# Twelve row buffers in the edge passes, smaller target chunks, and a first mixture with router, ranks, plan, unit widths and rounding rearranged

## The chip, the cores and the metric

One core of one Trainium2 chip runs one program. The metric is device time in microseconds of a whole execution. Beside the times there is one execution taken by the hardware profiler, whose trace gives every instruction's start and duration and the clock granted to TensorE.

## The reference

625 nodes with rows of 768, 20000 edges sorted by target. Four layers, each a graph part and a feed-forward part added to x:

```python
# layer 0, graph part: two GATv2 passes (8 heads of 96, then 1 head of 768)
e      = leaky_relu(fs[src] + fd[dst], 0.2)          # fs = x @ Ws + bs, fd = x @ Wd + bd
logits = einsum('ehd,hd->eh', e, attn)
alpha  = softmax over the edges of one target
out    = segment_sum(alpha * fs[src], dst)
# layer 0, feed-forward part: the first mixture, 8 experts, 2 of them per node
top_p, top_i = top_k(softmax(x @ router_w + router_b), 2)
h   = gelu(x @ w1[e] + b1[e])                        # 3072 wide
out = out + combine[:, e] * (h @ w2[e] + b2[e])      # for the chosen experts
# layer 1: two GAT passes, a gated layer with quantised weights
# layer 2: a normalised graph sum, a mixture of 6 experts (96 wide), 2 per node
# layer 3: two GAT passes, a mixture of 8 single-matrix experts, 2 per node
```

## The kernel before

The five engines (TensorE "PE", VectorE "DVE", ScalarE "ACT", GpSimd "POOL" and SyncE "SP", which issues plain loads and stores) have a program each, written out in order; semaphores join them. Nodes are held as T = 5 row tiles of R = 125. The program runs through sorting the edges, the linear layers, an attention pass and so on, one stage after another; the order of the work on each engine is that of the code.

*Edge passes (first_edges, second_edges).* The edges are cut into ES = 161 tiles of up to 128, each for one block of targets. For a tile, POOL gathers the source rows (`gathers`, L663) into one of EU = 8 row buffers `gs`; ACT copies them to PSUM (L1251 in the second pass); DVE builds a one-hot of the targets (L1660) from a "spread" copy of the target numbers, of which SP loads CH = 16 tiles at a time (`spread_targets`, L494, 512 KB each, two buffers); PE adds the target rows to the sources in PSUM by a product with it (L817); DVE weighs the sum (`weigh`, L1721) and finishes the logit (`finish`, L1728), and POOL scatters the tile's logits to memory (`scatter`, L676). POOL's loop is `gathers(i)`, then `scatter(i - 6)`: gathers run six tiles ahead. In the second pass there is one head, so a tile's row is 776 wide and its logit is one number.

*First mixture.* After the attention, LayerNorm rows `XN` arrive tile by tile. PE turns them (`transpose_rows`, L833), then multiplies all tiles with the router (`route`, L923: 30 products of two passes). DVE finds the two best experts (`route` on DVE, `picks`), PE counts for each row how many rows ahead of it chose the same expert (`ranks`, L958 and L961), and DVE works out the place of each row in expert-sorted "units" of TU = 256 slots (`make_plan`; `slots`, L2005). POOL scatters rows to the slots (L712), and SP loads a unit's rows. Meanwhile the gates weight the experts' biases, which are added to X (`mix_bias`, L939 and L1956).

A unit belongs to one expert. For each of NG = 12 groups of 256 hidden columns PE makes the first product (L991, L993) and the second of the group before (L1012 to L1022), each as a sum of a rounded part and a remainder: ACT rounds the weights (L1321, L1326), DVE subtracts to get the remainder (L2043, L2048); the hidden values are summed by DVE (L2056), go through Gelu on ACT (L1340), are rounded by DVE (L2067) and split (L2069, L2070). A unit with many empty slots is worked with 128 or 192 columns in place of 256: PE reads the number of empty eighths and branches to one of three copies of the code. Here the eight units are 128, 128, 192, 256, 192, 256, 192 and 192 wide.

SP waits for the ends of sections (`s_sec`) and then issues loads for later stages, among them `router(n)`, the router weights of mixture n.

## Time and profile before

| | us |
|---|---|
| median of 3 runs | 3496.84 (3494.66 to 3498.88) |
| profiled execution | 3497.12 |
| its span, first to last instruction | 3495.3 |
| mean granted clock of TensorE, share of full | 0.882 |
| first edge pass | 162 to 674 |
| second edge pass | 895.6 to 1386.5 |
| attention's end, router, ranks, plan, row scatter | 1386.5 to 1533.4 |
| first mixture, eight units | 1533.4 to 2296 |
| the rest (layers 1 to 3) | 2296 to 3495.3 |
| period of a group in a unit of 128, 192, 256 columns | 6.02, 6.91, 8.32 |

Times in the trace count from the first instruction. In rows of groups, "idle before" is the time that the engine stood ahead of these instructions, and behind it what ended most of it.

### The profile page before, as it was taken

Reading aid. Unit: us, or ns where it says so; the run is one execution under the profiler, and the core shown is the slowest. Engines: PE = TensorE matmul, PEld = TensorE weight load, DVE = VectorE, ACT = ScalarE, POOL = GpSimd, SP = SyncE. Lnnn points to the kernel's source line nnn. Section 1 sums busy time; section 2 is a strip of 40 time slices with the busy share of each in tenths; the row PEclk is TensorE's granted clock in tenths of the full one; section 3 lists DMA queues with packets and bytes.
Section 4 is the critical chain, followed back from the end, with each engine's and each line's share of the span. In section 5 each row is a group of like instructions: output and inputs, shape, how many; then the busy total and the mean of one; then the engine's idle time right before and its main releaser. Section 6 shows DMA issues by size and latency. Waiting matters only on the chain.

```text
span 3495.3 us, 38430 instructions
## 1 busy us (share of the span) xinstructions
PE 2735.3 (78%) x11874; PEld 1954.5 (56%) x11874; DVE 2170.3 (62%) x5194; ACT 1353.8 (39%) x2276; POOL 721.8 (21%) x756
## 2 busy tenths in 40 slices
PE   6877777687766654668899999968884888887998
PEld 3422222274322222457899999945743454656998
DVE  7788888893444433569877877856746234665332
ACT  5855555460222222136655656624512010534110
POOL 2056666400466665110000000020000000000000
PEclk9899999898877777769999999978896989996999
DMA  9745554532455554057765646640001011001220
GB/s 304 254 124 142 140 146 136 132 87 99 128 142 142 146 144 105 9 181 264 241 210 193 232 164 235 218 163 1 14 0 43 1 42 68 1 14 44 93 81 22
DMA packets 95207, 428.64 MB, mean 123 GB/s; under 512 B 27061, under 2 KB 27317, under 8 KB 89812
## 3 DMA queue, kind: packets, MB, share of 16 engines
q1 hardware_dynamic: 49690, 263.43, 22.7%
q0 software_dynamic: 45296, 162.38, 16.6%
q8 instruction: 125, 2.05, 0.2%
q14 instruction: 96, 0.79, 0.1%
HBM read 375.28 MB, written 50.44 MB: 122 GB/s over the span
## 4 chain that ended last, share of the span: by engine, by line
PE 56%; DVE 15%; issue 12%; POOL 6%; ACT 5%; DMA 4%; another core or an unknown queue 0%; SPq 0%; ACTq 0%; POOLq 0%; DVEq 0%
PE PS L849 10%; PE PS L1094 7%; PE PS L991 6%; PE PS L896 5%; PE PS L799 4%; POOL WB L663 3%; PE PS L993 3%; PE PS L796 3%; POOL logits L676 2%; DVE W L1769 2%; PE PS L1012 1%; PE PS L882 1%; PE PS L1014 1%; PE PS L1013 1%; DVE w1s L2043 1%
## 5 line engine op out<-in xcount | busy, mean ns | idle before, releaser
L817 PE MATMUL PS<-O,WB 125*128 x644 | 300.3, 616 | 176.1 <-DVE WB L1660 93.1
L991 PE MATMUL PS<-urowsT,w1s 128*128 128x384 f32 (+2 forms) x1164 | 368.5, 380 | 56.7 <-issue 31.9
L849 PE MATMUL PS<-WB,XT 128*125 128x384 f32 (+1 forms) x1120 | 383.7, 504 | 23.4 <-DMA WB<-in_L_gnn_Wos 12.9
L676 POOL DMA_INDIRECT logits<-lgr,key x322 | 318.6, 989 | 276.4 <-DVE lgr L1688 116.0
L663 POOL DMA_INDIRECT WB<-src_rows,idx x322 | 311.6, 968 | 309.3 <-DVE idf L1601 113.7
L817 PEld LDWEIGHTS PS<-O,WB 125*128 125x128 f32 x644 | 139.4, 234 | 336.4 <-issue 305.3
L1721 DVE SCALAR_TENSOR_TENSOR WB<-PS,WB 128x776 f32<-128x776 f32 x161 | 155.5, 966 | 273.5 <-remote 156.2
L849 PEld LDWEIGHTS PS<-WB,XT 128*125 128x125 f32 x1120 | 212.4, 191 | 187.5 <-issue 34.1
L896 PE MATMUL PS<-F,PT 125*125 125x96 f32 (+3 forms) x1500 | 293.9, 349 | 18.2 <-ACT PT L1285 8.2
L993 PE MATMUL PS<-urowsT,w1s 128*128 128x192 f32 (+2 forms) x1164 | 304.2, 261 | 0.0
L1251 ACT COPY PS<-WB 128x776 f32<-128x776 f32 x161 | 130.3, 809 | 439.4 <-DVE lgr L1728 146.4
L991 PEld LDWEIGHTS PS<-urowsT,w1s 128*128 128x128 f32 x1164 | 230.2, 198 | 82.1 <-issue 58.4
L896 PEld LDWEIGHTS PS<-F,PT 125*125 125x125 f32 x1500 | 231.9, 203 | 60.3 <-issue 17.4
L1094 PE MATMUL PS<-w3s,XT 128*128 128x384 f32 x1440 | 254.7, 339 | 11.1 <-DVE w3s L2136 11.1
L1094 PEld LDWEIGHTS PS<-w3s,XT 128*128 128x128 f32 x1440 | 254.5, 189 | 12.2 <-issue 12.2
L647 POOL TENSOR_TENSOR rstd<-var,mhalf 125x1 f32<-125x1 f32 x50 | 38.1, 763 | 1009.6 <-DVE var L1494 1009.6
L993 PEld LDWEIGHTS PS<-urowsT,w1s 128*128 128x128 f32 x1164 | 233.4, 201 | 0.0
L796 PE MATMUL PS<-O,WB 125*128 x322 | 150.4, 549 | 90.0 <-issue 74.8
L1965 DVE SCALAR_TENSOR_TENSOR X<-PS,comb,X 125x768 f32<-125x768 f32 x70 | 71.2, 1017 | 222.5 <-PE PS L1094 167.6
L2048 DVE TENSOR_TENSOR w2s<-PB,w2s 128x1536 fp32r<-128x1536 f32 x97 | 170.3, 1756 | 41.0 <-ACT w2s L1326 41.0
L882 PE MATMUL PS<-ident,W 125*125 125x125 f32 x650 | 113.8, 313 | 92.0 <-ACT W L1279 63.6
L2043 DVE TENSOR_TENSOR w1s<-XN,w1s 128x1536 fp32r<-128x1536 f32 x98 | 171.6, 1751 | 0.0
(342 smaller groups left out, 5289.7 us busy)
## 6 DMA issues: line engine op xcount, KB each, us to landing
XN<-in_L_ffn_w SPq DMA_DIRECT2D x98, 769.0 KB, 4.4
PB<-in_L_ffn_w SPq DMA_DIRECT2D x97, 768.0 KB, 5.5
logits<-NEG SPq DMA_DIRECT2D x8, 1367.2 KB
WB<-logits SPq DMA_DIRECT2D x5, 2187.5 KB
WB<-targets SPq DMA_DIRECT2D x20, 512.0 KB
slot_rows<-NEG POOLq DMA_DIRECT2D x13, 768.0 KB, 59.9
slot_outs<-NEG POOLq DMA_DIRECT2D x12, 768.0 KB, 91.2
C<-in_L_ffn_expert_w SPq DMA_DIRECT2D x8, 1152.0 KB, 5.4
```

Of the source, the lines that this page charges most:

```text
L663: pool.indirect_dma_start(out=gs[u], out_offset=None, in_=src_rows, in_offset=bass.IndirectOffsetOnAxis(ap=source[:, i:i + 1], axis=0)).th ...
L676: pool.indirect_dma_start(out=table, out_offset=bass.IndirectOffsetOnAxis(ap=key[:, i:i + 1], axis=0), in_=lgr[:, i % EU, 0:HEADS[g]["h"]] ...
L796: pe.matmul(zA, ohT[i % 2], O[0:R, bass.ds(c, 1), 0:HA].rearrange("p o n -> p (o n)"), start=False, stop=True, skip_group_check=True).then ...
L817: mm = pe.matmul(zw[i % 4][:, half, :], ohT[i % 2], O[0:R, bass.ds(c, 1), half * (GW // 2):(half + 1) * (GW // 2)] .rearrange("p o n -> p ...
L849: mm = pe.matmul(PS[0:R, 4 + g % 4, 0:hw], XT[:, k, t * R:(t + 1) * R], w[:, k, half * hw:(half + 1) * hw], start=(k == 0), stop=(k == kc ...
L896: mm = pe.matmul(PS[0:R, bank, 0:cw], PT[0:R, s % 2, b, :], F[0:R, b, col:col + cw], start=(b == 0), stop=(b == T - 1))
L991: pe.matmul(both(q % 2, columns), w1s[:, g % 2, 0, w:w + P], urowsT2[:, :, k * TU:k * TU + columns], start=k == 0, stop=False)
L993: mm = pe.matmul(PS[:, q % 2, 0:columns], w1s[:, g % 2, 1, w:w + P], urowsT2[:, 0, k * TU:k * TU + columns], start=False, stop=k == KD - 1)
L1094: mm = pe.matmul(PS[:, 4 + 2 * ((MB3 + d) % 2) + half, 0:384], XT2[:, a, k, t * R:t * R + P], w3s[:, 2 * u + k // 3, b, col:col + 384], st ...
L1721: dve.scalar_tensor_tensor(out=halves(gs[u]), in0=zw[i % 4], scalar=0.0, in1=halves(attx), op0=ALU.max, op1=ALU.mult, accum_out=dots[:, u, ...
L2043: dve.tensor_tensor(w1s[:, g % 2, 1, :], uw1[g % 2][:, 0:G1 - FC], w1s[:, g % 2, 0, :].bitcast(F32), ALU.subtract).then_inc(s_lo1, 1)
L2048: dve.tensor_tensor(w2s[:, g % 2, 1, :], uw2[g % 2], w2s[:, g % 2, 0, :].bitcast(F32), ALU.subtract).then_inc(s_lo2, 1)
```

## The change

- EU is 12. POOL's lead is `AHEAD = (6, EU - 2)`: six tiles in the first pass as before, ten in the second. `finish` waits for the scatter twelve tiles back instead of eight.
- CH is 8: 21 loads of 256 KB per pass instead of 11 of 512 KB, in another buffer.
- `route` on PE takes one tile and is called one tile behind the transposes, in all three mixtures.
- `ranks` makes three products instead of 20: DVE first adds up the choices of the tiles ahead (`above`).
- `make_plan` is called in DVE's `route`, before the gates; its last part (empty eighths) goes to `plan_empty`, which runs after the bias sums and now ends with a class of width, 0 for 192 columns, 1 for 128, 2 for 256.
- PE branches on the class, with the 192-column code first, the 128-column code in the inner and the 256-column code in the outer alternative.
- The hidden values are rounded by ACT right after their Gelu, which also takes over the wait for the buffer; DVE only splits them.
- SP loads `router(1)` after section 2 instead of 5 and `router(2)` after section 6, ahead of that section's other loads, instead of after section 7.

```diff
@@ constants
-EU = 8
-CH = 16
+EU = 12
+CH = 8
@@ SP
             sp.wait_ge(s_sec, 2)
+            router(1)
             params(2)
...
             sp.wait_ge(s_sec, 5)
-            router(1)
...
             sp.wait_ge(s_sec, 6)
+            router(2)
             params(6)
             linear_weights(7)
             linear_weights(8)
             params(7)
             sp.wait_ge(s_sec, 7)
-            router(2)
@@ POOL, edges(g)
-            LAG = 6
+            AHEAD = (6, EU - 2)
...
-                for i in range(ES + LAG):
+                ahead = AHEAD[g]
+                for i in range(ES + ahead):
                     if i < ES:
                         gathers(i)
...
-                    if i >= LAG:
-                        scatter(i - LAG, g)
+                    if i >= ahead:
+                        scatter(i - ahead, g)
@@ PE, transpose_rows(n, src, then=None)
+                    if then and t:
+                        then(t - 1)
+                if then:
+                    then(T - 1)
@@ PE, ranks
-                for t in range(T):
-                    for b in range(t + 1):
-                        pe.matmul(PS[0:R, 5, t * 8:(t + 1) * 8], before[:] if b == t else ones[0:R, 0:R],
-                                  pick[:, 2, b, :], start=(b == 0), stop=(b == t))
-                for t in range(T):
-                    mm = pe.matmul(PS[:, 6, 0:8], ones[0:R, :], pick[:, 2, t, :], start=(t == 0), stop=(t == T - 1))
-                mm.then_inc(s_rank, 1)
+                pe.matmul(PS[0:R, 5, 0:8 * T], before[:], pick[:, 2].rearrange("p t e -> p (t e)"),
+                          start=True, stop=False)
+                pe.matmul(PS[0:R, 5, 0:8 * T], ones[0:R, 0:R], above[:, 0:T].rearrange("p t e -> p (t e)"),
+                          start=False, stop=True)
+                pe.matmul(PS[:, 6, 0:8], ones[0:R, :], above[:, T], start=True, stop=True).then_inc(s_rank, 1)
@@ PE, unit
-                    with pe.If(eighths > 1):
-                        with pe.If(eighths > 3):
+                    with pe.If(width < 2):
+                        with pe.If(width < 1):
+                            groups(u, 3 * TU // 4)
+                        with pe.Else():
                             groups(u, TU // 2)
-                        with pe.Else():
-                            groups(u, 3 * TU // 4)
                     with pe.Else():
                         groups(u, TU)
@@ ACT, hidden(u, g)
+                    wait(act, s_ub, u * NG + g - 1)
                     for c in range(FC):
...
                         act.activation(part, part, ACT.Gelu).then_inc(s_ug, 1)
+                        act.wait_ge(s_ug, n + 1)
+                        large = hid2[:, g % 2, c, 0:384].rearrange("p (b n) -> p b n", b=2)[:, :, 0:P]
+                        act.copy(large, part.rearrange("p (b n) -> p b n", b=2)).then_inc(s_hh, 1)
@@ DVE, finish (second pass)
-                    wait(dve, s_alt[u % 2], 16 * (i // 2 - 3))
+                    wait(dve, s_alt[i % 2], 16 * ((i - EU) // 2 + 1))
@@ DVE, route and picks
                 if n == 0:
                     picks()
+                    make_plan()
                 dve.wait_ge(s_gex, n + 1)
...
+                for t in range(T):
+                    ins = dve.tensor_tensor(above[:, t + 1], above[:, t], pick[:, 2, t], ALU.add)
@@ DVE, split_hidden(u, g)
-                    wait(dve, s_ub, u * NG + g - 1)
...
-                        dve.wait_ge(s_ug, n + 1)
...
-                        dve.tensor_copy(large, rows_in).then_inc(s_hh, 1)
```

Where it moves instructions, the programs read as follows.

POOL at the start of the second edge pass, before (L663 gathers source rows, L676 scatters logits):

```order
L663 DMA WB<-src_rows,idx 128x776 x7
L676 DMA logits<-lgr,key 390753x1
L663 DMA WB<-src_rows,idx 128x776
L676 DMA logits<-lgr,key 390753x1
L663 DMA WB<-src_rows,idx 128x776
```

The same place after the change:

```order
L663 DMA WB<-src_rows,idx 128x776 x11
L676 DMA logits<-lgr,key 390753x1
L663 DMA WB<-src_rows,idx 128x776
L676 DMA logits<-lgr,key 390753x1
L663 DMA WB<-src_rows,idx 128x776
```

Eleven gathers instead of seven stand ahead of the first scatter; at the end of the pass eleven scatters instead of seven follow the last gather.

PE from the first mixture's transposes to its ranks, before (L833 turns rows, L923 is the router, L958 and L961 are the ranks):

```order
L833 MATMUL PS<-ident,XN 128x125 x30
L923 MATMUL PS<-rw,XT 125x8 x30
L958 MATMUL PS<-pick,before 125x8
L958 MATMUL PS<-pick,ones 125x8
L958 MATMUL PS<-pick,before 125x8
L958 MATMUL PS<-pick,ones 125x8 x2
L958 MATMUL PS<-pick,before 125x8
L958 MATMUL PS<-pick,ones 125x8 x3
L958 MATMUL PS<-pick,before 125x8
L958 MATMUL PS<-pick,ones 125x8 x4
L958 MATMUL PS<-pick,before 125x8
L961 MATMUL PS<-pick,ones 128x8 x5
```

The same place after the change (L834 turns rows, L927 is the router, L961 to L965 the ranks):

```order
L834 MATMUL PS<-ident,XN 128x125 x12
L927 MATMUL PS<-rw,XT 125x8 x6
L834 MATMUL PS<-ident,XN 128x125 x6
L927 MATMUL PS<-rw,XT 125x8 x6
L834 MATMUL PS<-ident,XN 128x125 x6
L927 MATMUL PS<-rw,XT 125x8 x6
L834 MATMUL PS<-ident,XN 128x125 x6
L927 MATMUL PS<-rw,XT 125x8 x12
L961 MATMUL PS<-pick,before 125x40
L963 MATMUL PS<-tiles_above,ones 125x40
L965 MATMUL PS<-tiles_above,ones 128x8
```

The router's products of three tiles stand between transposes, those of two behind the last; three products take the place of twenty.

ACT in one group of the first mixture, before (L1333 adds the bias, L1340 is Gelu, L1321 and L1326 round weights):

```order
L1333 ACTIVATE F<-PS,b1c 128x256 x2
L1340 ACTIVATE F<-F 128x256 x2
L1321 CAST w1s<-XN 128x1536
L1326 CAST w2s<-PB 128x1536
L1333 ACTIVATE F<-PS,b1c 128x256 x2
```

The same place after the change (L1342 is Gelu, L1345 rounds hidden values):

```order
L1333 ACTIVATE F<-PS,b1c 128x256 x2
L1342 ACTIVATE F<-F 128x256
L1345 CAST hid<-F 128x2x128
L1342 ACTIVATE F<-F 128x256
L1345 CAST hid<-F 128x2x128
L1321 CAST w1s<-XN 128x1536
L1326 CAST w2s<-PB 128x1536
```

Two roundings that stood on DVE as L2067 now stand between the Gelus and the rounding of the weights.

## Rows read from the trace of the kernel before

**Rows 1.** Windows: stretch, its length, busy time per engine, clock, DMA share, GB/s.
```profile
895.60:1386.50 490.90, 305.01 (x659) 141.90 (x657) 203.53 (x648) 130.32 (x161) 315.43 (x322) 0.76 0.54 142
```

**Rows 2.** Groups of the second edge stage: count, busy, mean ns, idle before.
```profile
L676 POOL DMA_INDIRECT logits<-lgr,key x161 | 158.9, 987 | 126.7 <-issue 57.7 <-DVE lgr L1728 56.2 <-DMA logits<-lgr,key 12.9
L663 POOL DMA_INDIRECT WB<-src_rows,idx x161 | 156.6, 973 | 146.5 <-DVE O L1640 97.8 <-issue 48.1 <-DMA logits<-lgr,key 0.6
L1721 DVE SCALAR_TENSOR_TENSOR WB<-PS,WB 128x776 f32<-128x776 f32 x161 | 155.5, 966 | 273.5 <-remote 156.2 <-PE PS L817 78.2 <-issue 37.6
```

**Rows 3.** Timeline around tiles 52 to 57: start, duration, engine, operation, [idle].
```profile
1050.91 1.56 PE L817 MATMUL PS<-O,WB 125*128 x4 [1.16 <-ACT PS L1251]
...
1058.65 0.98 POOL L663 DMA_INDIRECT WB<-src_rows,idx  x1 [0.30 <-issue]
1061.11 0.97 DVE L1721 SCALAR_TENSOR_TENSOR WB<-PS,WB 128x776 f32<-128x776 f32 x1 [7.88 <-remote]
...
1062.63 0.98 POOL L676 DMA_INDIRECT logits<-lgr,key  x1 [3.00 <-issue]
```

**Rows 4.** Timeline of GpSimd where the second edge stage begins.
```profile
910.26 1.00 POOL L676 DMA_INDIRECT logits<-lgr,key  x1 [5.82 <-DVE lgr L1728]
```

**Rows 5.** Chain of waits where the first edge stage begins.
```profile
165.04 8.42 DMA WB<-targets
```

**Rows 6.** Chain of waits from the first router to the first unit.
```profile
1473.21 12.41 PE PS L923 x60
...
1489.58 6.47 PE PS L958 x30
1496.05 2.15 PE PS L961 x10
...
1502.10 0.18 DVE slots L2005
...
1516.65 12.39 DMA slot_rows<-XN,slots
...
1533.44 2.84 PE PS L973 x12
```

**Rows 7.** Timeline of VectorE after the slots are known.
```profile
1504.67 0.16 DVE L2014 TENSOR_SCALAR plan<-plan 128x8 f32<-128x8 f32 x1
...
1511.16 1.82 DVE L1956 TENSOR_TENSOR X<-PS,X 125x768 f32<-125x768 f32 x2
...
1523.00 2.62 DVE L2027 MEMSET PS<- 128x3072 f32 x1 [0.59 <-issue]
```

**Rows 8.** Timeline of one group in a 128-wide unit.
```profile
1572.37 0.75 DVE L2056 TENSOR_TENSOR F<-PS,F 128x256 f32<-128x256 f32 x2
1572.82 0.75 ACT L1340 ACTIVATE F<-F 128x256 f32<-128x256 f32 x2 [1.79 <-DVE F L2056]
...
1573.34 0.29 DVE L2067 CAST hid<-F 128x256 fp32r<-128x256 f32 x1 [0.22 <-ACT F L1340]
...
1573.48 1.46 ACT L1321 CAST w1s<-XN 128x1536 fp32r<-128x1536 f32 x1
...
1575.05 1.75 DVE L2043 TENSOR_TENSOR w1s<-XN,w1s 128x1536 fp32r<-128x1536 f32 x1
```

**Rows 9.** Chain of waits at the branches of 192-wide units, first and last of five pieces.
```profile
1707.89 1.85 issue
...
2202.54 3.40 issue
```

**Rows 10.** Windows just after the branch of a 192-wide unit.
```profile
1709.00:1716.00 7.00, 6.26 (x23) 6.29 (x24) 4.43 (x6) 2.54 (x3) 0.00 (x0) 0.51 0.52 166
1716.00:1723.00 7.00, 7.00 (x46) 7.00 (x46) 5.41 (x10) 4.53 (x6) 0.00 (x0) 1.00 0.31 98
```

**Rows 11.** Chain of waits at the second router.
```profile
2805.89 0.60 SPq L506
...
2809.92 8.16 issue
```

More of the change, by code:

```diff
@@ L209, in build @@
         place_of = sb("place_of", [R, T, 8])
+        above = sb("tiles_above", [R, T + 1, 8])
         slotf = sb("slotf", [R, 2, T])
@@ L259, in build @@
         ohT = [WB[0:R, (EU + 1) * GW + P * b:(EU + 1) * GW + P * (b + 1)] for b in range(2)]
-        spread_ids = [WB[:, (EU + 1) * GW + 2 * P + 1024 * b:(EU + 1) * GW + 2 * P + 1024 * (b + 1)].bitcast(F16)
-                      for b in range(2)]
+        spread_ids = [PTz[:, CH * P // 2 * b:CH * P // 2 * (b + 1)].bitcast(F16) for b in range(2)]
         ltile = WB[0:R, 0:10000].rearrange("p (u n h) -> p u n h", u=2, h=8)
@@ L821, in second_edges, with transpose_rows @@
                     c, then = then, block(i + 2) if i + 2 < ES else None
-            def transpose_rows(n, src):
+            def transpose_rows(n, src, then=None):
                 per = TR_CHUNKS[n] // 2
@@ L914, in attend, with route @@
                 sum_up(units - 1)
-            def route(n, m):
+            def route(n, m, t):
                 e = N_EXP[n]
                 pe.wait_ge(s_rw, 48 * (n + 1))
-                for t in range(T):
-                    pe.wait_ge(s_trc, 2 * T * m + 2 * t + 2)
-                    for k in range(KD):
-                        mm = pe.matmul(PS[0:R, 4, t * 8:t * 8 + e], XT[:, k, t * R:(t + 1) * R], rw[:, k, 0:e],
-                                       start=(k == 0), stop=(k == KD - 1))
-                mm.then_inc(s_rtp, 1)
+                pe.wait_ge(s_trc, 2 * T * m + 2 * t + 2)
+                for k in range(KD):
+                    mm = pe.matmul(PS[0:R, 4, t * 8:t * 8 + e], XT[:, k, t * R:(t + 1) * R], rw[:, k, 0:e],
+                                   start=(k == 0), stop=(k == KD - 1))
+                if t == T - 1:
+                    mm.then_inc(s_rtp, 1)
             def mix_bias(n):
@@ L1983, in make_plan @@
                 units, start, end = plan[:, 0, :], plan[:, 1, :], plan[:, 2, :]
-                left, last = plan[:, 3, :], plan[:, 4, :]
+                last = plan[:, 4, :]
                 link(dve.tensor_scalar(units, PS[:, 6, 0:8], 0.5, None, ALU.is_gt))
@@ L2012, in make_plan, with plan_empty @@
                 dve.tensor_copy(nunits[:], plan[:, 2, 7:8]).then_inc(s_plan, 1)
+            def plan_empty():
+                units, end, left, last = plan[:, 0, :], plan[:, 2, :], plan[:, 3, :], plan[:, 4, :]
                 link(dve.tensor_scalar(last, last, ROUND, None, ALU.add))
@@ L2028, in plan_empty @@
                 link(dve.tensor_scalar(paired[:], emptyf[:], 1.5, None, ALU.is_gt))
-                dve.tensor_copy(empty[:], emptyf[:]).then_inc(s_plan, 1)
+                scratch = uexpf[:, 0:NU]
+                link(dve.tensor_scalar(scratch, emptyf[:], 1.5, 2.0, ALU.is_lt, ALU.mult))
+                link(dve.scalar_tensor_tensor(out=emptyf[:], in0=emptyf[:], scalar=3.5, in1=scratch,
+                                              op0=ALU.is_gt, op1=ALU.add))
+                dve.tensor_copy(widths[:], emptyf[:]).then_inc(s_plan, 1)
             def mixture0():
@@ L2248, in _ @@
             dve.memset(ones[:], 1.0)
+            dve.memset(above[:, 0], 0.0)
             dve.wait_ge(s_idx, 48)
```

28 lines of the change are left out of this document (13 added, 15 removed).

## The prediction, made before the changed kernel ran

> **What bounds the kernel now.** I read the windows by stage first, to see which engine is full where. The largest stage that the change touches is the second pass over the 161 edge tiles: 490.9 us, with no engine full: TensorE busy 305 us at a granted clock of 0.76, VectorE 204, ScalarE 130, GpSimd 315 [rows 1]. The groups of that stage explain the gap. GpSimd issues a gather (L663, 973 ns) and a scatter (L676, 987 ns) per tile, 161 of each, and stands 0.30 us ahead of each, as the bracket of a GpSimd row that waits for nothing shows [rows 2, 3]. 158.9 + 156.6 + 322 x 0.30 = 412 us is therefore the least time in which GpSimd can issue the stage, and the stage lasts 79 us more. Of the idle time in the row of L663, 97.8 us lie ahead of the stage; inside it the waits are those of the scatters.
>
> Why GpSimd stalls is in the row of VectorE's weighing: 156.2 us of its idle time in 33 waits ended by something that the profile cannot name ("remote") [rows 2]. The timeline shows one of them. TensorE's product for a tile starts at 1050.91 and takes 1.56 us; VectorE weighs that tile only at 1061.11, after 7.88 us of idleness. Meanwhile GpSimd goes on issuing until 1059.63, stands for 3.00 us because the next scatter needs the logits of this late tile, and resumes at 1062.63 [rows 3]. The pattern returns some 20 times, about every 24.5 us, two late tiles each time, and VectorE always goes on around or shortly after the moment at which GpSimd has used up its lead of six gathers. 20 x 3 us, 5.8 us at the start, where GpSimd waits for the first logits [rows 4], and some 10 us at the end make the 79.
>
> Next the chain of waits, for serial pieces: the first edge stage starts behind one load of spread targets, 8.42 us [rows 5]; the router, the ranks and the plan make a chain from 1473.21 to the first unit of the mixture at 1533.44 [rows 6]. Last the first mixture (767 us, eight units of twelve groups). In a 128-wide unit VectorE runs without a gap and the period is 6.02 us; in wider ones TensorE is full, 7.00 of 7.00 us [rows 8, 10].
>
> **The change part by part.** The profiled execution takes 3497.1 us, 1.8 us more than its span and 0.3 more than the median of the runs; the sum is made against it.
>
> *Second edge stage, 12 buffers, gathers 10 ahead.* At the start eleven gathers (13.9 us at 1.26) stand before the first scatter instead of seven, so most of the 5.8 us wait goes: -5. For the stalls I take the rows literally: the late result comes when GpSimd stops. Then each late spell gets four tiles longer (4 x 2.56 = 10.3 us), GpSimd still runs dry and stands about 3 us, but there are fewer spells. With 10.3 us added to 24.5 there are 14 instead of 20 in the stage: 6 x 3 = 18 us. Four more tiles of backlog must also be worked off, at 2.56 - 1.57 = 1 us gained per tile; at 1.57 us each that is some 10 tiles, 16 us more, and leaves 9 or 10 spells: 10.5 x 3 = 32 us. With the start that is -23 to -37; I take -30. The bounds are -5 (the spells stay as many) and -66 (none is left; the tail stays). No row shows a lead other than six in this stage, so this is the least certain term.
>
> A rule of the Trainium skill speaks against the reading that GpSimd holds VectorE up. "SBUF — State Buffer", section "Who interferes with whom", says that a VectorE instruction with at most one SBUF input and outside the two-port modes doesn't contend with GpSimd. The weighing L1721 reads PSUM and one SBUF row, so by the rule its lateness has another cause and need not grow with GpSimd's run; the stage would then give the -66 instead of -30. The trace bears the rule out only in that the weighing runs at its usual 0.97 us once it starts.
>
> *Chunks of 8 tiles instead of 16.* The first two loads are half as large. The wait is 8.42 us [rows 5]; it can't shrink by more than half, and TensorE is busy with masks for most of it. -2.5 (bounds 0 and -4.2). The 10 further loads fall 24 us apart and are asked for a chunk ahead: nothing.
>
> *Router products per turned tile.* At the first router 60 passes take 12.41 us after the last transpose [rows 6], 2.5 us per tile. Rows of tiles 0 to 2 arrive some 8 us apart, so their products go into TensorE's idle time; products of two tiles remain behind the transposes: -4.9. At the second router all rows come in a burst and TensorE is busy from the first transpose to the last product; the chain shows 8.16 us of "issue", which is the products themselves [rows 11]. Another order of the same work gives nothing there, and the third router is alike: 0. So the early load of the second router's weights is worth nothing either. The third router's three loads now stand ahead of a linear layer's weights on SyncE: +1, from the 0.60 us of such an issue [rows 11] (bounds 0 and 1.8).
>
> *Ranks in three products.* 40 passes take 6.47 + 2.15 us [rows 6]; six remain, 1.8 us with their latency, and VectorE gets five linked additions ahead of them, 1.0 us: -5.8.
>
> *Plan ahead of the gates.* The slots no longer change place with the gates in time alone: before, the gates filled the wait for the ranks, so they cost nothing; now they follow the plan (2.9 us) and delay only the bias product. Slots: 1502.10 - 4.9 - 5.8 = 1491.4. The scatters of rows (the last one lands 12.39 us after 1516.65) move with them, and rows would be in place at 1522.7 instead of 1533.4 [rows 6]. But the part from 1504.67 to 1511.16 is now behind the bias sums, ahead of the memsets [rows 7]: the gates end near 1497, twenty bias products of 0.64 us and the last sum bring 1513.5, + 6.5 + memsets with their gaps 4.1 + five small operations 1.0 = 1525.2. That wait takes the place of the rows': the unit starts at 1525.4, -8 (bounds -5 and -10.7).
>
> *Rounding on ScalarE.* Before, in a 128-wide unit, the weight cast L1321 starts 1.11 us after the sum (1572.37 to 1573.48) and VectorE's L2043, at 1575.05, starts just as that cast ends and just as VectorE is free [rows 8]. Now ScalarE does Gelu, copy, Gelu, copy, each waiting for the one before: two copies of about 0.36 and the latencies put L1321 0.9 us later, L2043 with it, while VectorE saves 2 x 0.29 that it can't use. +0.9 x 24 groups = +21 (bounds -14, where VectorE's saving counts, and +26). In wider units TensorE hides it; the new loop of 6.9 us is about as long as TensorE's 6.91 in a 192-wide one: +3 (0 to +66, if nothing hides it).
>
> *Branches.* At the starts of the four 192-wide units the chain holds five pieces in which TensorE waits for nothing but its own sequencer, from 1.85 to 3.40 us, 13.6 in sum [rows 9]; it is in the jump to that code. In the stretch after it the clock stands at 0.51 and then at 1.00 [rows 10], that is 1.2 and 2.4 GHz: 12 us more over four units, of which I count half. Now that code falls through; its jump at the end gets longer by 1 us and the two narrow units get a jump at their start, mostly under VectorE's work: -13.6 - 6 + 4 + 1 = -15 to -18; I take -18 (bounds 0 and -23).
>
> Sum: -30 - 2.5 - 8 + 1 + 21 + 3 - 18 = -33.5, 3497.1 - 33.5 = 3463.6; in the median of runs **3463 us**, own range 3448 to 3478 (12 either way from the edge term, the rest from the mixture's).
>
> **Rivals.** (A) The late results have a length of their own and a lead of ten covers them: stage -66, total -70, **3427**. For it: GpSimd stops 3 us only, so little more lead would do. Against: the release follows GpSimd's stop nearly each time. (B) The spells come as often as before and GpSimd loses the same in each: stage -5, **3488**. For it: nothing in the rows says what starts a spell; against: a longer spell alone spaces them. (C) Slower: rounding on ScalarE is not hidden in the wider units. Each of their 72 groups may lose up to 0.92 us, 66 in all: **3529**. It decides from 0.55 us a group on, where it eats the rest of the gain and 7 us more. Against: TensorE full there, and ScalarE works only 4.53 of 7.00 us there [rows 10]. (D) The idle time at a 192-wide start isn't the jump's, and moving the branch does nothing: **3481**.
>
> **Numbers.** Forecast 0.42, A 0.20, B 0.20, D 0.10, C 0.06, another loss 0.02. The runs of before lie between 3494.66 and 3498.88, so about 0.2%, 7 us, can be told from no change. B lies at that edge and is halved: faster 0.42 + 0.20 + 0.10 + 0.10 = 0.82, same 0.11, slower 0.07. The range runs from A to B, each with a few us of the smaller terms' bounds, 3424 to 3492.
>
> **What would show it.** Second edge stage: 14 to 9 "remote" spells, each some 10 us longer, length near 460; under A near 425, GpSimd without gaps; under B near 486. First unit at 1525 relative to the end of the second attention as now, VectorE's last small operation ahead of it. Period of a 128-wide group 6.9 us, ScalarE waiting for itself. No gap of over 2 us at the first 192-column product. Wrong would be above all the number of spells.

## The result and the profile after

The changed kernel takes 3506.05 us, the median of 12 runs (3500.81 to 3511.02), beside 3493.32 us of the kernel before (13 runs): the ratio is 1.0034 [1.0025, 1.0043], so it is slower by about 0.3%, 12 us. The forecast was 3463. The profiled execution takes 3509.95 us, its span is 3508.2 us and the mean granted clock 0.877, against 3497.12, 3495.3 and 0.882. The forecast's sum was -33.5 us, the traces differ by +12.8, so 46 us are to be found.

Where the two traces drift apart, in us from the first instruction:

| place | before | after | difference so far |
|---|---|---|---|
| first edge pass, last scatter | 674.7 | 671.1 | -3.6 |
| second edge pass, first gather | 895.6 | 890.8 | -4.8 |
| second edge pass, last scatter | 1386.5 | 1386.1 | -0.4 |
| first hidden sum of the first mixture | 1544.9 | 1534.4 | -10.5 |
| last hidden sum of the first mixture | 2293.2 | 2289.9 | -3.3 |
| second router, first transpose | 2806.7 | 2803.15 | -3.6 |
| second router, last product | 2818.0 | 2820.9 | +2.9 |
| eighth linear layer (number 7), first product | 2945.2 | 2951.2 | +6.0 |
| third router, first transpose | 3182.8 | 3191.4 | +8.6 |
| third router, last product | 3197.8 | 3210.2 | +12.4 |
| end of the span | 3495.3 | 3508.2 | +12.9 |

The second edge pass, which was to give 30 us, lost 4.4; the two later routers, which were to give nothing, lost 10.2. The parts between go much as forecast in sum.

**Second edge pass.** The window of the stage in the kernel after (stretch, length, busy time per engine, clock, DMA share, GB/s) answers to [rows 1]:

```profile
890.80:1386.10 495.30, 304.66 (x659) 140.62 (x657) 203.23 (x648) 130.33 (x161) 315.25 (x322) 0.74 0.53 141
```

All engines are as busy as before, the clock is 0.74 instead of 0.76, and the stage is 495.3 us long. The groups in it answer to [rows 2]:

```profile
L676 POOL DMA_INDIRECT logits<-lgr,key x161 | 158.8, 987 | 129.9 <-DVE lgr L1733 65.8 <-issue 50.9 <-DMA logits<-lgr,key 13.2
L663 POOL DMA_INDIRECT WB<-src_rows,idx x161 | 156.4, 972 | 148.5 <-DVE O L1645 98.4 <-issue 48.9 <-DMA logits<-lgr,key 1.2
L1726 DVE SCALAR_TENSOR_TENSOR WB<-PS,WB 128x776 f32<-128x776 f32 x161 | 155.5, 966 | 277.9 <-remote 162.0 <-PE PS L818 89.8 <-issue 24.6
```

VectorE still stands 162.0 us for the unnamed signal, in 30 waits (before 156.2 in 33), and GpSimd still stands 129.9 us ahead of scatters (126.7). GpSimd's rows at the start of the stage show that the lead does what it should there, as [rows 4] has it for before:

```profile
890.81 1.18 POOL L663 DMA_INDIRECT WB<-src_rows,idx  x1 [98.37 <-DVE O L1645]
...
904.97 1.03 POOL L676 DMA_INDIRECT logits<-lgr,key  x1 [0.31 <-issue]
```

Eleven gathers stand ahead of the first scatter, and the 5.82 us of waiting are gone. Nor do rows come late any more. ScalarE's waits for gathered rows, before and then after (total us, times, longest), nearly vanish:

```profile
ACT PS L1251 <- DMA WB<-src_rows,idx: 130.4, 75, 8.6
ACT PS L1251 <- DMA WB<-src_rows,idx: 19.2, 12, 3.1
```

ScalarE now copies the median tile 17.1 us after its gather was issued, where it was 5.1 us before. Yet the stage is no shorter, as other waits take the place of these. The timeline of a late tile answers to [rows 3]:

```profile
929.75 1.91 PE L818 MATMUL PS<-O,WB 125*128 x5
...
938.69 0.97 POOL L663 DMA_INDIRECT WB<-src_rows,idx  x1 [0.30 <-issue]
942.29 0.97 DVE L1726 SCALAR_TENSOR_TENSOR WB<-PS,WB 128x776 f32<-128x776 f32 x1 [6.44 <-remote]
...
943.81 0.98 POOL L676 DMA_INDIRECT logits<-lgr,key  x1 [4.15 <-DVE lgr L1733]
```

TensorE's product of this tile is done at 931.7 (the profile models where products end), and VectorE begins to weigh it at 942.29, after 6.44 us in which nothing named is missing. The weighing waits for TensorE's semaphore alone, and the trace has its update only at 942.27: it is the signal that comes late. GpSimd issues its last gather at 938.69 and then stands 4.15 us for the logits of the late tile. The first five such spells come every 24 us or so, as before. GpSimd had only 8.0 us of issuing left when the product was done (before, in [rows 3], 7.2 us, from 1052.47 to 1059.63), although its gathers were ten tiles ahead: its loop pairs gather i + 10 with scatter i, so it stops when it runs out of finished logits. The four tiles more of lead lie in the buffers as rows that ScalarE has not taken yet, and not as finished logits.

Over the whole stage, let a spell be a run of tiles that VectorE weighs more than 2 us after the end of their product. There are 16 spells with 53 late tiles, and 20 with 56 before. From the end of the product that is held longest to GpSimd's stop it is 8.1 us in the median spell, and 7.2 before.

**From the first router to the end of the first unit's first products.** The chain of waits of the kernel after, with rows that answer to [rows 5] (first row) and [rows 6]:

```profile
165.19 6.73 DMA PT<-targets
...
1471.17 2.32 PE PS L927 x12
1473.49 1.35 PE PS L834 x6
1474.84 4.86 PE PS L927 x24
...
1484.65 0.64 PE PS L961 x2
1485.29 0.42 PE PS L963 x2
1485.71 0.39 PE PS L965 x2
...
1489.62 0.20 DVE slotf L2012
...
1518.67 2.63 DVE PS L2037
...
1522.92 2.83 PE PS L976 x12
```

The load of the chunk, the first row, is 1.7 us shorter. Only two tiles' products, 24 passes in 4.86 us, stand behind the last transposes; the ranks' products last 1.45 us, and the last step of the slots begins at 1489.62 instead of 1502.10. The rows' landing (12.39 us in [rows 6]) has left the chain; the gates, bias products and VectorE's plan and memsets stand in it instead, as forecast, and the unit begins at 1522.92 instead of 1533.44.

**First mixture.** The timeline of ScalarE in a group of a 128-wide unit answers to [rows 8]:

```profile
1572.97 0.42 ACT L1342 ACTIVATE F<-F 128x256 f32<-128x256 f32 x1 [1.85 <-DVE F L2070]
1573.42 0.41 ACT L1345 CAST hid<-F 128x256 fp32r<-128x256 f32 x1
1573.73 0.41 ACT L1342 ACTIVATE F<-F 128x256 f32<-128x256 f32 x1
1574.18 0.41 ACT L1345 CAST hid<-F 128x256 fp32r<-128x256 f32 x1
1574.49 1.47 ACT L1321 CAST w1s<-XN 128x1536 fp32r<-128x1536 f32 x1
...
1579.92 0.42 ACT L1342 ACTIVATE F<-F 128x256 f32<-128x256 f32 x1 [1.85 <-DVE F L2070]
```

The weight cast L1321 starts 1.52 us after the Gelu instead of 0.66, and the next group follows after 6.95 us (forecast 6.9; before 6.02). What the loop costs VectorE stands in its groups for the mixture (window 1530 to 2300), where the last column is its idle time:

```profile
L2080 DVE TENSOR_TENSOR hid<-F,hid 128x256 fp32r<-128x256 f32 x192 | 81.7, 425 | 73.0 <-ACT hid L1345 73.0
L2056 DVE COPY b1c<-XN 128x2 f32<-128x2 f32 x97 | 16.4, 169 | 76.3 <-ACT w1s L1321 76.3
```

73.0 us of waiting for the copy on ScalarE and 76.3 us for the weight cast behind it. Length of the units, from the first hidden sum of one to that of the next, in us:

| unit, width | 0, 128 | 1, 128 | 2, 192 | 3, 256 | 4, 192 | 5, 256 | 6, 192 | 7, 192 |
|---|---|---|---|---|---|---|---|---|
| before | 80.2 | 79.4 | 93.1 | 107.9 | 91.3 | 107.6 | 95.8 | 93.1 |
| after | 92.3 | 90.4 | 90.2 | 104.5 | 88.5 | 110.9 | 90.4 | 88.3 |

That is +23.1 in the 128-wide units, -15.9 in the 192-wide ones and nothing in the others, in sum +7.2, where the forecast had +24 for the rounding and -18 for the branches.

**Second and third router.** Windows of the two routers after, and then before:

```profile
2803.10:2821.00 17.90, 17.68 (x90) 17.39 (x90) 2.40 (x6) 5.72 (x11) 0.03 (x1) 0.54 0.70 199
3191.40:3210.20 18.80, 18.61 (x90) 18.51 (x90) 2.46 (x7) 4.73 (x10) 0.04 (x1) 0.50 0.33 126
```

```profile
2806.70:2818.10 11.40, 11.32 (x90) 11.10 (x90) 2.32 (x5) 5.14 (x11) 0.00 (x0) 0.87 0.91 261
3182.80:3197.80 15.00, 14.92 (x90) 14.82 (x90) 2.35 (x5) 4.36 (x10) 0.00 (x0) 0.64 0.45 162
```

The same 90 passes, with TensorE busy without a gap in all four, take 17.7 us instead of 11.3 and 18.8 instead of 15.0. The granted clock is the difference: 0.54 for 0.87, and 0.50 for 0.64. In TensorE's timeline after, the pieces read:

```profile
2803.15 1.50 PE L834 MATMUL PS<-ident,XN 125*128 125x125 f32 x12 [3.36 <-DVE XN L1511]
2804.72 2.66 PE L927 MATMUL PS<-rw,XT 128*125 128x6 f32 x12
2807.23 1.49 PE L834 MATMUL PS<-ident,XN 125*128 125x125 f32 x6
2808.52 2.53 PE L927 MATMUL PS<-rw,XT 128*125 128x6 f32 x12
```

Twelve passes of products take 2.53 us, 0.21 us each. The trace's records of the granted clock have it at full until 2815.09 before, near the end of the router; now it falls to half, 1.2 GHz, at 2804.65, as the first products begin, and stays there.

### The profile page after: what moved, and what is told of

Same layout as the page of the kernel before. It is cut to its first block, busy times and chain, and to the rows that moved or that the text cites. A ratio compares the mean times of both kernels' runs of the same rounds, so it can differ in the third digit from the quotient of the medians.

```text
span 3508.2 us, 38411 instructions
## 1 busy us (share of the span) xinstructions
PE 2741.0 (78%) x11840; PEld 1956.1 (56%) x11840; DVE 2118.5 (60%) x5010; ACT 1416.0 (40%) x2468; POOL 721.7 (21%) x756
## 4 chain that ended last, share of the span: by engine, by line
PE 52%; DVE 18%; issue 11%; ACT 10%; POOL 3%; DMA 3%; another core or an unknown queue 2%; SPq 0%; ACTq 0%; DVEq 0%; POOLq 0%
PE PS L854 11%; PE PS L1097 7%; PE PS L901 6%; PE PS L818 4%; PE PS L800 4%; DVE w1s L2057 3%; DVE w2s L2062 3%; ACT w1s L1321 3%; PE PS L994 3%; PE PS L797 3%; PE PS L887 2%; POOL WB L663 2%; ACT F L1342 2%; PE PS L996 1%
## 5 line engine op out<-in xcount | busy, mean ns | idle before, releaser
L663 POOL DMA_INDIRECT WB<-src_rows,idx x322 | 311.5, 967 | 311.0 <-DVE idf L1606 113.6
L676 POOL DMA_INDIRECT logits<-lgr,key x322 | 318.5, 989 | 276.2 <-DVE lgr L1693 108.5
L1726 DVE SCALAR_TENSOR_TENSOR WB<-PS,WB 128x776 f32<-128x776 f32 x161 | 155.5, 966 | 277.9 <-remote 162.0
L901 PEld LDWEIGHTS PS<-F,PT 125*125 125x125 f32 x1500 | 232.6, 204 | 60.6 <-issue 17.8
L887 PE MATMUL PS<-ident,W 125*125 125x125 f32 x650 | 113.5, 312 | 93.1 <-ACT W L1279 63.8
L1234 ACT COPY PS<-WB 128x392 f32<-128x392 f32 x161 | 78.8, 489 | 235.1 <-PE PS L789 224.2
```

The source lines that it names most:

```text
L663: pool.indirect_dma_start(out=gs[u], out_offset=None, in_=src_rows, in_offset=bass.IndirectOffsetOnAxis(ap=source[:, i:i + 1], axis=0)).th ...
L676: pool.indirect_dma_start(out=table, out_offset=bass.IndirectOffsetOnAxis(ap=key[:, i:i + 1], axis=0), in_=lgr[:, i % EU, 0:HEADS[g]["h"]] ...
L887: tr = pe.transpose(PSz[0:R, 1024 * (1 + s % 2) + b * P:1024 * (1 + s % 2) + b * P + R], src[:, b * R:(b + 1) * R], ident[0:R, 0:R])
L901: mm = pe.matmul(PS[0:R, bank, 0:cw], PT[0:R, s % 2, b, :], F[0:R, b, col:col + cw], start=(b == 0), stop=(b == T - 1))
L1726: dve.scalar_tensor_tensor(out=halves(gs[u]), in0=zw[i % 4], scalar=0.0, in1=halves(attx), op0=ALU.max, op1=ALU.mult, accum_out=dots[:, u, ...
```

## The experiments

Unless it is said otherwise the edit is made in the changed kernel. In the diffs - and + stand for it and the experiment.

**Lead of six.** The twelve buffers stay, the gathers run six ahead as before.

```
-            AHEAD = (6, EU - 2)
+            AHEAD = (6, 6)
```

> The changed kernel with gathers six tiles ahead in the second edge stage instead of ten; twelve buffers stay. Theory: a late spell is ended by a pause of GpSimd and begins some 10 us after GpSimd has resumed, and how far GpSimd runs on during it is set by the logits that are finished and not yet scattered, not by the lead of the gathers. Then the stage stays at 488 to 497 us with some 20 spells of about 24 us, and the whole at 3503 to 3509. Rival 1: the lead of ten does harm of its own (larger backlog), and six gives the 491 of before, less the 5 us lost at the start: the whole up to 5 us shorter. Rival 2: the lead is worth something that another part hides: 10 us or more longer.

3503.26 us, ratio to before 1.0038 [1.0026, 1.0050]; with the lead of ten it is 1.0034. The stage is 483.7 us long here. VectorE's wait for the unnamed signal, in the list of waits (total us, times, longest):

```profile
DVE WB L1726 <- remote: 114.7, 22, 7.9
```

So ten tiles of lead are worth nothing that can be measured. The stage itself differs that much between executions of equal work: with the lead of ten it is 495.3 us in the changed kernel, 484.9, 483.9, 477.6 and 487.7 in the profiles of four experiments below that leave it alone, and before, with six, it was 490.9. Of spells, counted as above, there are 16 here, as many as with the lead of ten. A term of -30 would have shown in the times; one of a few us either way is left open.

**Routers in the old order.** Mixtures 2 and 3 (numbers 1 and 2) make all transposes first, as before; the first mixture keeps the new order.

```
-            transpose_rows(7, XN, lambda t: route(1, 7, t))
+            transpose_rows(7, XN)
+            for t in range(T):
+                route(1, 7, t)
...
-            transpose_rows(10, XN, lambda t: route(2, 10, t))
+            transpose_rows(10, XN)
+            for t in range(T):
+                route(2, 10, t)
```

> The changed kernel with the router's products after all transposes again, in the second and third mixture alone. Theory: with six transposes between short runs of router products TensorE's granted clock stands at its lower level through both routers, and the same work takes 17.8 and 18.7 us instead of 11.3 and 14.9: undoing it gives 8 to 11 us, the whole near 3496. Rival: the clock falls there for what came before (the idle time ahead of the transposes), 3.5 us earlier in the program's time, and the order of the products has no part in it: no change, 3503 to 3509.

3492.82 us, 1.0009 [0.9998, 1.0021] of before: 0.25% (9 us) below the changed kernel's ratio. The second router's products in TensorE's timeline, and the windows of the second and the third router:

```profile
2798.19 7.92 PE L927 MATMUL PS<-rw,XT 128*125 128x6 f32 x60
...
2794.80:2806.20 11.40, 11.29 (x90) 11.06 (x90) 2.36 (x6) 5.14 (x11) 0.01 (x1) 0.87 1.03 292
3176.40:3192.20 15.80, 15.76 (x90) 15.67 (x90) 2.31 (x4) 4.63 (x10) 0.00 (x0) 0.61 0.41 150
```

The second router is back at 11.3 us and a granted clock of 0.87, with the products at 0.13 us a pass, and the third at 15.8 us and 0.61. The instructions are the same, so it is their order that decides the clock here. All twelve profiles of this case agree: in the six with products between the transposes the two routers take 17.5 to 17.8 and 18.6 us, in the six with all transposes first 11.0 to 11.4 and 14.9 to 15.8. What in the order it is that keeps the clock down stays open.

**Rounding on VectorE.** ScalarE does two Gelus in a row again, VectorE rounds.

```
                 def hidden(u, g):
-                    wait(act, s_ub, u * NG + g - 1)
...
-                        act.wait_ge(s_ug, n + 1)
-                        large = hid2[:, g % 2, c, 0:384].rearrange("p (b n) -> p b n", b=2)[:, :, 0:P]
-                        act.copy(large, part.rearrange("p (b n) -> p b n", b=2)).then_inc(s_hh, 1)
...
                 def split_hidden(u, g):
+                    wait(dve, s_ub, u * NG + g - 1)
...
+                        dve.wait_ge(s_ug, n + 1)
+                        dve.tensor_copy(large, rows_in).then_inc(s_hh, 1)
```

> The changed kernel with the hidden values of the first mixture rounded on VectorE again, all else kept. Theory: the chain sum, Gelu, copy, Gelu, copy, weight cast on ScalarE makes the 128-wide group 6.95 us instead of 6.02; undoing it gives 24 x 0.93 = 22 us, leaves 192- and 256-wide groups at 6.91 and 8.32, and the whole comes near 3485. Rival: part of what the wider units gained (some 16 us) came from the rounding and not from the branches; then 128-wide units gain 22 and the 192-wide ones lose some of it: 3490 to 3500.

3467.95 us, 0.9937 [0.9915, 0.9959] of before, 0.97% (34 us) below the changed kernel's ratio. VectorE's groups of the mixture, for the two rows of after above and the rounding itself (L2077):

```profile
L2079 DVE TENSOR_TENSOR hid<-F,hid 128x256 fp32r<-128x256 f32 x190 | 80.9, 426 | 6.6
L2077 DVE CAST hid<-F 128x256 fp32r<-128x256 f32 x190 | 55.2, 291 | 7.7 <-ACT F L1341 7.1 <-issue 0.3
L2052 DVE COPY b1c<-XN 128x2 f32<-128x2 f32 x95 | 16.1, 169 | 15.7 <-ACT w1s L1321 15.3
```

VectorE works 55 us more and stands 30 us ahead of these three rows instead of 149 ahead of two. The period in 128-wide units is 6.02 us again. In the 192-wide units three of the first groups after the branch now come at 6.02 us, a fourth at 6.7 or 6.8, and only then do they come at TensorE's 6.91, so a unit lasts 85.7 to 87.4 us; with rounding on ScalarE all groups but the first come at 6.95. The mixture, first to last hidden sum, takes 727.9 us instead of 755.5: of the 27.6 us, 19.4 lie in the 128-wide units, 12.8 in the 192-wide ones, and -4.7 in the 256-wide ones, for which no run shows a cause. The second edge stage, which this edit leaves alone, is 11.4 us shorter in this profile than in that of the changed kernel, so the rounding's own part of the 34 us is nearer to 28.

**Pauses of GpSimd.** Do the late spells hang on GpSimd's issuing without a break? First it waits, in the second pass, for the landing of the scatter just issued, after every third one; then, in a second kernel, for the landing of the gather just issued, after every fourth.

```
                         scatter(i - ahead, g)
+                        if g == 1 and (i - ahead) % 3 == 2:
+                            pool.wait_ge(s_alt[(i - ahead) % 2], 16 * ((i - ahead) // 2 + 1))
```

> The changed kernel in which GpSimd, after every third scatter of the second edge stage, waits for that scatter to have landed, a pause of 1 to 2 us per 7.7 us of issuing. Theory: VectorE gets TensorE's results late only while GpSimd has issued without a pause for some 10 us, so with these pauses there are hardly any late spells: the waits put down to a remote cause fall from 162 us to under 30, and the stage takes 412 + 53 x 1.3 to 1.7, 480 to 505 us. Rival: the spells have another clock than GpSimd (the position in the program, the landing of rows); they stay some 20, and the pauses come on top: 530 us or more, the whole 40 us longer.

```
                         scatter(i - ahead, g)
+                        if g == 1 and i < ES and i % 4 == 3:
+                            pool.wait_ge(s_gat[i % EU], 16 * ((ES - i % EU + EU - 1) // EU + i // EU + 1))
```

> The changed kernel in which GpSimd, after every fourth scatter of the second edge stage, waits for the gather that it issued just before to have landed. A gather lands some 3.5 us after its issue, 1.2 us after the scatter behind it is issued, so the pause is some 1.2 us in place of the 2.3 us that waiting for a scatter cost. Theory: a short pause every 10.3 us resets whatever makes results late: remote waits under 40 us, stage 412 + 40 x 1.2 = 460 to 470 us, the whole 15 to 25 us shorter than the changed kernel (3482 to 3490). Rival: the spell begins within ten microseconds or needs a longer pause; then the spells stay and the stage takes 485 to 530.

3556.04 us, 1.0183 [1.0154, 1.0211], and 3517.22 us, 1.0072 [1.0045, 1.0099]. The groups of the stage with the first pause (columns as above):

```profile
L663 POOL DMA_INDIRECT WB<-src_rows,idx x161 | 156.3, 971 | 254.8 <-DMA logits<-lgr,key 123.4 <-DVE O L1647 97.3 <-issue 34.1
L1728 DVE SCALAR_TENSOR_TENSOR WB<-PS,WB 128x776 f32<-128x776 f32 x161 | 155.6, 967 | 314.1 <-PE PS L820 264.1 <-issue 44.6 <-remote 4.3
L1253 ACT COPY PS<-WB 128x776 f32<-128x776 f32 x161 | 130.3, 809 | 480.5 <-DMA WB<-src_rows,idx 447.0 <-DVE lgr L1735 24.3 <-issue 9.3
```

The unnamed waits have gone: 4.3 us in 2 waits, and 4.9 us in 2 with the second pause. By the lists of waits GpSimd pauses 2.4 us 52 times in the one (123.4 us) and 1.9 us 36 times in the other (70.0 us), longer than was expected of either, and the stage is 540.8 and 498.5 us long. ScalarE now waits some 350 us for rows inside the stage (the row's 447.0 less 97.3 ahead of the first): GpSimd's issuing, 412 us and the pauses, has become the bound, so what the spells cost comes back as pauses and more.

One thing limits what this shows: the pauses also empty the pipeline behind GpSimd: ScalarE waits for rows at 141 and 133 of the 161 tiles, so a spell could also be missing because TensorE never has a tile in hand. Against it, with the lead of six it waited at 75 tiles and 20 spells came all the same. The loading of code is unlikely to be the cause: the stage has 21 packets of the kind "instruction" with either pause and in the changed kernel alike.

**No register loads at TensorE.** The product that adds the target rows always takes block 0; this leaves out the choice of the block.

```
-                c, then = block(0), block(1)
...
-                                       O[0:R, bass.ds(c, 1), half * (GW // 2):(half + 1) * (GW // 2)]
+                                       O[0:R, 0:1, half * (GW // 2):(half + 1) * (GW // 2)]
...
-                    c, then = then, block(i + 2) if i + 2 < ES else None
```

> The changed kernel with TensorE's product of the second edge stage always on the first block of targets, so that TensorE's program loads no block number into a register per tile. It leaves out the choice of the block. Theory L: the late results are TensorE's sequencer, held up in such a load while GpSimd issues: without loads no late spell, remote waits near 0, the stage 415 to 440 us. Rival: what is late is the signal of the product itself; the loads have no part in it, and the stage stays at 480 to 497 with some 20 spells.

3487.88 us in one run. VectorE still waits 131.9 us for the unnamed signal, 31 times, in a stage of 474.7 us. The spells stay without the loads, so these don't hold the signal back.

**Three parts undone.** Routers 2 and 3 in the old order, the third router's loads back behind section 7 on SyncE, rounding on VectorE; buffers, chunks, first router, ranks, plan and branches as changed. The first and the last edit are those above; the loads:

```
             sp.wait_ge(s_sec, 6)
-            router(2)
...
             sp.wait_ge(s_sec, 7)
+            router(2)
```

> The changed kernel with three parts undone: the router's products after all transposes in the second and third mixture, the third router's loads after section 7 again, the hidden values rounded on VectorE. What stays: buffers, chunks, the first router per tile, ranks, plan, classes with the 192-wide code first. Theory: the terms add up: -34 (rounding) -9 (router order) -3 (loads), so 46 under the changed kernel: ratio to the kernel before 0.990, some 3455 where before is at 3489. Rival: the router's gain came from what else moved in that run; then 0.993 to 0.995.

3460.26 us, 0.9914 [0.9890, 0.9939]: the fastest kernel here, 0.86% below before. What the loads do is seen at linear layer 7, which comes behind them. SyncE's timeline of the changed kernel, then TensorE's first product of that layer in the changed kernel and here:

```profile
2936.31 0.35 SPq L506 DMA_DIRECT2D rw<-in_L_ffn_router_w  x1
...
2938.33 2.03 SPq L471 DMA_DIRECT2D PB<-in_L_gnn_b  x1
2940.40 0.91 SPq L500 DMA_DIRECT2D WB<-in_L_gnn_W  x2
...
2951.16 4.00 PE L854 MATMUL PS<-WB,XT 128*125 128x384 f32 x6 [8.65 <-DMA WB<-in_L_gnn_W]
...
2897.99 4.84 PE L854 MATMUL PS<-WB,XT 128*125 128x384 f32 x7 [6.80 <-DMA WB<-in_L_gnn_W]
```

Three router loads of 0.34 us stand ahead, and a later issue takes 2.03 us; the weights of linear layer 7 are asked for at 2940.40, and the layer starts 6.0 us later than before, of which 2.9 came with the stages ahead of it. The loads are not all of the rest. TensorE's wait for these weights is 8.65 us in this profile, but 7.75 to 7.94 in the six other profiles with the loads ahead, where the same issue takes 0.43 us in place of 2.03. With the loads behind section 7 the wait is 6.67 to 6.89 in four profiles, and it was 5.81 in the kernel before. So the loads cost about 1 us, the slow issue another in this one profile, and 1 us has another, unknown cause.

**Old branch order.** The kernel with three parts undone, with the widths' branches as before.

```
-                        with pe.If(width < 1):
-                            groups(u, 3 * TU // 4)
-                        with pe.Else():
+                        with pe.If(width > 0):
                             groups(u, TU // 2)
+                        with pe.Else():
+                            groups(u, 3 * TU // 4)
```

> The same as the run with three parts undone, but with the 128-wide code as the one that TensorE falls into and the 192-wide code in the inner alternative, as before the change. Theory: the jump to the 192-wide code costs TensorE 2 to 4 us at each of four starts and some of its clock after them: 13 to 22 us more than with the new order. Rival: the starts wait for VectorE anyway, the order is worth under 5 us.

3483.23 us, 0.9983 [0.9969, 0.9997] of before: 0.69%, or 24 us, above the kernel that it is compared with, with some 10 us of uncertainty in the two intervals. In its chain of waits the pieces that wait for nothing but TensorE's sequencer are back at 192-wide starts; the last row is from the chain of the kernel with three parts undone, at the start of the second 128-wide unit:

```profile
1886.51 3.40 issue
...
2089.53 3.05 issue
...
2181.75 3.09 issue
...
1599.37 3.30 issue
```

With the new order the chain has none there; it has one at the start of the second 128-wide unit, whose code now lies behind a jump. The four 192-wide units take 343.9 us in the kernel with three parts undone and 365.1 here: 21.2 us, of which the pieces, with one of 0.41, are 10. The narrow and the 256-wide units are 1.9 and 1.4 us shorter here, so the mixture is 17.9 us longer. The second edge stage, which the two kernels share, is longer here too in these two profiles (487.7 for 477.6 us), so the branches' own part of the 24 is nearer to 18. "Advanced Engine Details and Errata" of the Trainium skill, section "Control Flow Timing", gives some 0.1 us for a compare and branch; the pieces here are thirty times as long, and the measurement decides: what costs is going to code that lies behind a jump. In each of the four pieces shown, the list of DMA transfers has one packet of 16 KB of the kind "instruction", so the code that is jumped to is being loaded then; that TensorE waits for just this packet is a reading and not shown.

**Breaks without waiting for a DMA.** In the kernel with three parts undone, GpSimd gets one small memset after every third scatter, then three in a row, each waited for.

```
+                        if g == 1 and i % 3 == 2 and i < ES - EU:
+                            pool.memset(WB[:, 11000 + i:11001 + i], 0.0)
```

> The kernel with three parts undone, and in the second edge stage one small memset of GpSimd after every third scatter, which puts another operation between its transfers without a wait. Theory 1: it is the standing still of GpSimd that lets late results through, so an operation without a pause does nothing: some 20 spells as before, stage 475 to 490 us plus 50 memsets of 0.2 us; ratio to the kernel before 0.990 to 0.994. Theory 2: any break in the row of transfer issues is enough: remote waits under 40 us, the stage 425 to 440 us, ratio 0.977 to 0.982.

```
+                        if g == 1 and i % 3 == 2 and i < ES - EU:
+                            for k in range(3):
+                                pool.memset(WB[:, 11000 + 8 * i + k:11001 + 8 * i + k], 0.0).then_inc(s_idle, 1)
+                                pool.wait_ge(s_idle, i // 3 * 3 + k + 1 - 9)
```

> The same with three memsets after every third scatter, each waited for before GpSimd goes on, a break of some 0.6 to 1 us. Theory 1: a pause shorter than the 1.9 us that worked before is enough: remote waits under 40 us, the stage 412 + 50 x 0.8 + the tail of 15, 460 to 470 us, ratio 0.985 to 0.989. Rival: so short a break does not end the spells; the stage takes 480 to 530 us, ratio 0.993 or more.

3463.03 us, 0.9917 [0.9901, 0.9934], and 3462.55 us, 0.9919 [0.9901, 0.9938]: no change against the kernel without memsets (0.9914). GpSimd's timeline with the longer breaks:

```profile
1014.00 0.43 POOL L696 MEMSET WB<- 128x1 f32 x3
...
1018.64 0.98 POOL L677 DMA_INDIRECT logits<-lgr,key  x1 [2.96 <-DVE lgr L1738]
```

GpSimd breaks off for 0.43 us between DMAs every 8 us or so and still runs dry at 1018.64, where it waits 2.96 us for late logits. The unnamed waits are 150.4 us in 27 waits with the short break and 130.9 in 31 with the longer. A break of 0.12 or 0.43 us does nothing; waits of 2 us for a landing made the spells vanish. Whether it is the length of the break or that the DMA has landed was not taken apart. The length is a fair guess: in the changed kernel the late signal of a spell comes 1.1 to 2.9 us after the end of GpSimd's last operation in 14 of the 16 spells.

## Why the prediction was wrong

**The step that failed most: the edge term, -30, measured 0.** The prediction took it that "each late spell gets four tiles longer", 10.3 us, and that therefore "there are fewer spells". From the end of the late product to GpSimd's stop, the median spell got 0.9 us longer. There are 16 spells for 20, but the lead of six in the changed kernel has 16 too, and GpSimd loses what it did: rival B's case, with its -5 at the start not to be seen either (stage +4.4 in the traces, 0.04% between the ratios of lead ten and six). The size rested on the reading that GpSimd stops when its lead of gathers is used up. It stops for the logits of the late tile, and the lead of gathers gives it no more of those, since the next spell begins while the rows gathered ahead still lie in their buffers. [Rows 3] held a sign of it: the 7.2 us of issuing behind the late product are less than three tiles of 2.56 us, where the lead was six. That the late signal comes when GpSimd stops held, and the spells are gone when it pauses 2 us, while they stay without register loads and with short breaks; that the pauses of GpSimd as such end them is likely and not shown, as said above. The rule of the Trainium skill that the prediction weighed ("SBUF — State Buffer", section "Who interferes with whom", no contention between GpSimd and such a VectorE instruction) agrees with the weighing's unchanged 0.97 us. It would have given -66 only if the lateness were a length that a lead can cover; that was rival A, and it fell too. What holds the signal from TensorE to VectorE back is still open.

**The second step: "another order of the same work gives nothing there", 0, measured +10.2** (9 by the times). The work is the same and TensorE hardly waits, but it runs at 1.2 GHz where the old order had 2.4 GHz for most of the second router and part of the third. The prediction took the duration of the passes from one order, with the clock that it was granted there, and carried it to an order that no trace showed. By "TensorE: Matmul & The Clock Gate" of the Trainium skill, section "Part 1: The HAM clock gate", the clock follows how busy TensorE has been; the row has it busy 17.68 of 17.90 us at a granted 0.54, so busy time as the profile counts it doesn't tell the clock here.

**Third, a size: rounding in the wider units, +3, measured +8.** In the 192-wide units it is 12.8 us, since with the new branch order those units have groups at 6.02 in which TensorE doesn't hide it, and -4.7 in the 256-wide ones; the bound of 0 to 66 held that. Rival C, with its 66, did not come.

**The terms that held.** Rounding on ScalarE in the narrow units: the period was forecast at 6.9 and is 6.95, and the term of +21 measures 19.4 in the experiment; the 23.1 between before and after hold the jump to the second narrow unit too. SyncE: +1, and about 1. Branches: -18, and 17.9 in the mixture, so rival D fell; but the prediction's own terms (-13.6 - 6 + 4 + 1) add up to -14.6, and it took -18 without a reason, so the nearness is in part luck. Plan, ranks and first router: -8 for the unit's start, -10.1 from the last scatter to the first hidden sum, with the bias path ahead of it as said. Chunks: -2.5, measured -3.6. The mixture as a whole moved by +7.2 us against +6; as its parts, rounding +27.6 for +24 and branches -17.9 for -18, leave another -2.5 that no experiment isolates, the nearness of that sum is in part luck too.

So, by the two traces, 34 of the 46 missing us are the edge term, 10 the routers, and the rest, 2 at linear layer 7 among it, is small differences of both signs.

## What to carry to other kernels

Before costing a deeper lead, find what the engine that runs dry waits for: a lead helps only if it gives that engine more of what it waits for. A pattern seen with one depth does not say how it scales. Work put on an engine that seems half idle is dear when it stands in a loop through two engines: compare the loop's length, not the busy share. Don't break up a run of TensorE's passes when all inputs are there; here the same instructions in another order were granted half the clock, and the granted clock of that stretch is the row to look at.

## What was not expected of the hardware

VectorE stood 30 times, up to 8.6 us and 162.0 us in all, for TensorE's signal in the second edge stage, while GpSimd issued indirect DMAs without a break; with waits of about 2 us for a landing every three or four tiles it did so 2 times (4.3 and 4.9 us), and with breaks of 0.12 or 0.43 us for 150.4 and 130.9 us, within what the profiles without breaks have (114.7 to 162.4). Transposes in sixes between products of twelve passes left TensorE at 1.2 GHz for all but the first 1.5 of 17.7 us although it was hardly idle, while the same 90 passes with all transposes first had a mean granted clock of 0.87. The jump into a copy of the code held TensorE up for 3.0 to 3.4 us in three of four units (0.41 in the other), and half of its cost, 11 of 21 us in four units, shows only in the lengths of the units.
